# A decoder layer on eight cores: loads, context products, key rotation and the helper engines' work put in another order

### Which function is being tuned?

```python
# x, ctx: (32, 64, 128) float32; 16 heads of 8; 9 feed-forward experts of 256 (1 shared, 8 routed, best 2 taken)
x = x + attn(layernorm(x))                # q, k, v = projections of the normed x
#   per head: state = retention * state + Gamma * outer(v_t, k_t);  y_t = (W_static + state) q_t;  y @ out_w.T + out_b
x = x + xattn(layernorm(x), ctx, ctx, mask)
#   q = rope(ln(x) @ Wq.T); k = rope(ctx @ Wk.T); v = ctx @ Wv.T
#   causal, masked softmax(q k / sqrt(8)) v;  @ Wo.T + bo
x = x + ffn(layernorm(x))                 # gates = sigmoid(xf @ Wg), top 2 normalised
#   (silu(x Ws1) * (x Ws3)) Ws2 + sum over experts of w * (silu(x We1) * (x We3)) We2, over 3
```

### Which lines change?

The loads are reissued in another order and on other queues: kv, without the context's value weights wv, is second on SyncE's queue, wqkv takes its place on ScalarE's queue, and wv travels with outp, whose issue now waits until x has landed. cross and the first third of w_in come ahead of the mask's constants. On TensorE the two products of the context's keys stand ahead of the transposes of the normed x. VectorE rotates the keys straight out of PSUM, and ScalarE's two copies and GpSimd's three operations go. GpSimd makes the scale of q before the low parts of expert weights 1 to 5; one of these comes between the scale and the folds, two after the folds, and two after the third norm's inverse deviations. ScalarE makes four of its eight late high parts before the softmax, two between the two copies of the raw values and two after the table of Silu.

```diff
-HIGH_EARLY = 1
-LOW_EARLY, LOW_ROTATED, LOW_MIDDLE, LOW_BEFORE_NORM = 1, 2, 4, 6
+HIGH_EARLY, HIGH_MIDDLE, HIGH_LATE = 1, 5, 7
+LOW_EARLY, LOW_MIDDLE, LOW_FOLDED, LOW_POOL = 1, 2, 4, 6
-KV = dict(ctxT=TOK, wk=2 * D, wv=D)
-OUTP = dict(w_out_rep=HD * D, w_outT=D, w_static=128)
+KV = dict(ctxT=TOK, wk=2 * D)
+OUTP = dict(wv=D, w_out_rep=HD * D, w_outT=D, w_static=128)
...
             sp.dma_start(x[0][:, :, :], a["x"]).then_inc(loaded["x"], 16)
-            sp.dma_start(wqkv[:, :, :], a["wqkv"]).then_inc(loaded["wqkv"], 16)
+            sp.dma_start(kv[:, :], a["kv"]).then_inc(loaded["kv"], 16)
+            sp.wait_ge(loaded["x"], 16)
             sp.dma_start(outp[:, :], a["outp"]).then_inc(loaded["outp"], 16)
+            sp.dma_start(cross[:, :], a["cross"]).then_inc(loaded["cross"], 16)
...
+            load_w_in(0)
             sp.dma_start(score_bias[0:SEQ, :, :], a["causal"]).then_inc(loaded["causal"], 16)
...
-            pool.wait_ge(loaded["small"], 16)
-            for n, table in enumerate((rope_cos, rope_sin)):
-                pool.wait_ge(k_raw_done, n + 1)
-                pool.tensor_tensor(by_batch(k_parts[:, n]), by_batch(k_raw[:, n]), table.unsqueeze(1).broadcast_to([128, BATCH, SEQ]),
-                                   ALU.mult).then_inc(k_part, 1)
-            pool.wait_ge(k_part, 2)
-            pool.tensor_tensor(k_rope[:, :], k_parts[:, 0], k_parts[:, 1], ALU.add).then_inc(k_rot, 1)
...
             pool.wait_ge(q_rot, NT)
-            low_weights(range(LOW_EARLY, LOW_ROTATED))
             pool.wait_ge(aggr_done[1], NT)
...
-            low_weights(range(LOW_ROTATED, LOW_MIDDLE))
+            low_weights(range(LOW_EARLY, LOW_MIDDLE))
...
-            low_weights(range(LOW_MIDDLE, LOW_BEFORE_NORM))
+            low_weights(range(LOW_MIDDLE, LOW_FOLDED))
 
             for t in range(NT):
                 inv_std(2, t)
+            low_weights(range(LOW_FOLDED, LOW_POOL))
...
             act.dma_start(small[:, :], a["small"]).then_inc(loaded["small"], 16)
-            act.dma_start(kv[:, :], a["kv"]).then_inc(loaded["kv"], 16)
+            act.dma_start(wqkv[:, :, :], a["wqkv"]).then_inc(loaded["wqkv"], 16)
...
-            for n in range(2):
-                act.wait_ge(kctx_mm, n + 1)
-                act.activation(k_raw[:, n], kctx_bank[n], ACT.Copy).then_inc(k_raw_done, 1)
...
-            high_weights(range(HIGH_EARLY, NX))
+            high_weights(range(HIGH_EARLY, HIGH_MIDDLE))
...
-            for j in range(NT):
-                raw_values(j)
+            raw_values(0)
+            high_weights(range(HIGH_MIDDLE, HIGH_LATE))
+            raw_values(1)
 
             act.activation(table_ready[:, 1:2], neg_half[:, :], ACT.Silu)
+            high_weights(range(HIGH_LATE, NX))
...
+            turn_context(0)
+            turn_context(1)
             for t in range(NT):
                 turn_norm(0, t)
-            keep_busy(BUSY["before_v"], bank[7])
+            keep_busy(BUSY["before_v"], bank[2])
...
-            turn_context(0)
-            turn_context(1)
+            pe.wait_ge(loaded["outp"], 16)
             context_values(range(BATCH))
 
-            pe.wait_ge(k_raw_done, 2)
+            pe.wait_ge(k_part, 2)
...
+            dve.wait_ge(loaded["small"], 16)
+            for n, table in enumerate((rope_cos, rope_sin)):
+                dve.wait_ge(kctx_mm, n + 1)
+                dve.tensor_tensor(by_batch(k_parts[:, n]), by_batch(kctx_bank[n]), table.unsqueeze(1).broadcast_to([128, BATCH, SEQ]),
+                                  ALU.mult).then_inc(k_part, 1)
+            dve.wait_ge(k_part, 2)
+            dve.tensor_tensor(k_rope[:, :], k_parts[:, 0], k_parts[:, 1], ALU.add).then_inc(k_rot, 1)
             dve.wait_ge(loaded["mask"], 16)
```

More of the change, by code:

```diff
@@ L85, in build @@
         kvp = columns(kv, KV)
-        ctxT, wk, wv = kvp["ctxT"], kvp["wk"].rearrange("q (n d) -> q n d", n=2), kvp["wv"]
+        ctxT, wk = kvp["ctxT"], kvp["wk"].rearrange("q (n d) -> q n d", n=2)
         wqkv = sb("wqkv", [D, 3, D])
@@ L94, in build @@
         op = columns(outp, OUTP)
+        wv = op["wv"]
         w_out_rep, w_outT, w_static = op["w_out_rep"].rearrange("q (i d) -> q i d", i=HD), op["w_outT"], op["w_static"]
@@ L142, in build @@
         prod = sb("prod", [128, IP, 2, TOK])
-        k_raw = sb("k_raw", [128, 2, TOK])
         k_parts = sb("k_parts", [128, 2, TOK])
@@ L239, in build @@
         kctx_mm = sem("kctx_mm")
-        k_raw_done = sem("k_raw_done")
         k_part = sem("k_part")
@@ L317, in _, with load_w_in @@
             sp.dma_start(x[0][:, :, :], a["x"]).then_inc(loaded["x"], 16)
-            sp.dma_start(wqkv[:, :, :], a["wqkv"]).then_inc(loaded["wqkv"], 16)
+            sp.dma_start(kv[:, :], a["kv"]).then_inc(loaded["kv"], 16)
+            sp.wait_ge(loaded["x"], 16)
             sp.dma_start(outp[:, :], a["outp"]).then_inc(loaded["outp"], 16)
+            sp.dma_start(cross[:, :], a["cross"]).then_inc(loaded["cross"], 16)
+            def load_w_in(n):
+                piece = slice(w_piece * n, w_piece * n + w_piece)
+                sp.dma_start(w_in[:, piece], a["w_in"][:, piece]).then_inc(loaded_w_in[n], 16)
+            load_w_in(0)
             sp.dma_start(score_bias[0:SEQ, :, :], a["causal"]).then_inc(loaded["causal"], 16)
             sp.dma_start(bias_sel[:, :], a["bias_sel"]).then_inc(loaded["bias_sel"], 16)
[L322 to L325, removed]
+            for n in range(1, W_LOADS):
+                load_w_in(n)
             sp.dma_start(w2[:, :, :, :], a["w2"]).then_inc(loaded["w2"], 16)
@@ L787, in up @@
             def up(e):
-                if e < LOW_BEFORE_NORM:
+                if e < LOW_POOL:
                     pe.wait_ge(w_lo_ready, e + 2)
                 else:
-                    pe.wait_ge(late_lo_ready, e - LOW_BEFORE_NORM + 1)
+                    pe.wait_ge(late_lo_ready, e - LOW_POOL + 1)
                 if e == 1:
@@ L1142 @@
         wqkv=by_row_tile(g["L0_attn_Wqkv_w"].reshape(3, D, D)).transpose(2, 0, 1),
-        outp=joined(dict(w_out_rep=np.repeat(w_outT.reshape(HEADS, 1, HD, D), HD, axis=1), w_outT=w_outT, w_static=w_static), OUTP),
+        outp=joined(dict(wv=g["L0_xattn_Wv"].T, w_out_rep=np.repeat(w_outT.reshape(HEADS, 1, HD, D), HD, axis=1), w_outT=w_outT, w_static=w_static), OUTP),
         causal=const["causal"],
@@ L1155 @@
         own = slice(BATCH * c, BATCH * c + BATCH)
-        kv = dict(ctxT=g["ctx_1024"][own].reshape(TOK, D).T, wk=np.stack([wk, wk[:, swap]], axis=1), wv=g["L0_xattn_Wv"].T)
+        kv = dict(ctxT=g["ctx_1024"][own].reshape(TOK, D).T, wk=np.stack([wk, wk[:, swap]], axis=1))
         per_core.append(dict(shared, x=np.ascontiguousarray(g["x"][own].reshape(NT, 128, D).transpose(1, 0, 2)), mask=np.ascontiguousarray(g["mask_BxS2_if1"][own]),
```

### Where does the old version spend its time?

One profiled execution on the slowest core, in us unless ns is written; L12 is line 12 of the kernel. 1 busy time (PEld: TensorE's weight loads), 2 busy tenths in 40 slices (PEclk: granted clock), 3 DMA queues, 4 the chain that ended last, 5 costly groups with the idle time before them and its releaser, 6 DMA issues.

```text
span 60.2 us, 1254 instructions; the slowest of 8 cores (59.0 to 60.2 us)
## 1 busy us (share of the span) xinstructions
PE 51.7 (86%) x447; PEld 41.0 (68%) x447; DVE 40.3 (67%) x110; ACT 29.8 (49%) x72; POOL 26.6 (44%) x42
## 2 busy tenths in 40 slices
PE   4997499986999989388959869999999999999940
PEld 1342187764798934157547339999999999999920
DVE  0745324999990499996495853559997968835750
ACT  0470360699997999999806534224033033032100
POOL 5607560099985457999999520891000000000000
DMA  0699998999999500000000000000000000000002
GB/s 0 162 144 223 282 277 273 324 314 323 302 292 341 201 6 5 5 0 0 11 0 0 0 0 0 0 0 0 0 11 0 0 0 0 0 0 0 0 13 74
DMA packets 1896, 5.39 MB, mean 90 GB/s; under 512 B 355, under 2 KB 1123, under 8 KB 1763
## 3 DMA queue, kind: packets, MB, share of 16 engines
q1 hardware_dynamic: 1597, 4.92, 26.8%
q10 hardware_dynamic: 294, 0.41, 3.4%
HBM read 5.20 MB, written 0.13 MB: 88 GB/s over the span
## 4 chain that ended last, share of the span: by engine, by line
PE 56%; POOL 12%; DMA 10%; DVE 9%; ACT 5%; issue 3%; SPq 1%; POOLq 0%
PE banks L760 22%; PE banks L821 13%; DMA wqkv<-in_wqkv 10%; PE banks L601 7%; POOL w_in_lo L372 6%; PE banks L587 3%; POOL fold L402 2%; ACT w_gamma L452 2%; POOL fold L404 2%; PE banks L562 1%; PE banks L699 1%; DVE q_parts L919 1%; PE banks L707 1%; PE banks L628 1%; POOL q_scale L395 1%
## 5 line engine op out<-in xcount | busy, mean ns | idle before, releaser
L535 ACT ACTIVATE silu<-banks 128x512 f32<-128x512 f32 x9 | 5.4, 600 | 14.0 <-PE banks L760 14.0
L760 PE MATMUL banks<-x_hi,w_in_hi 128*128 128x256 f32 x36 | 10.9, 303 | 0.0
L760 PE MATMUL banks<-x_hi,w_in_lo 128*128 128x256 f32 x36 | 10.1, 281 | 0.0
L760 PE MATMUL banks<-x_lo,w_in_hi 128*128 128x256 f32 x36 | 10.0, 282 | 0.0
L1029 DVE TENSOR_TENSOR hid<-banks,silu 128x512 f32<-128x512 f32 (+1 forms) x10 | 6.3, 635 | 5.0 <-ACT silu L535 3.7
L821 PE MATMUL banks<-w,hid 128*128 128x128 f32 x72 | 9.4, 275 | 0.0
L821 PEld LDWEIGHTS banks<-w,hid 128*128 128x128 f32 x72 | 8.8, 191 | 0.0
L372 POOL TENSOR_TENSOR w_in_lo<-w_in,w_in_hi 128x512 fp32r<-128x512 f32 x6 | 7.5, 1270 | 1.9 <-DVE q_rope L922 1.6
L545 PE MATMUL banks<-const-float32-0.0,zero 128*128 128x512 bf16 x22 | 7.5, 465 | 0.3 <-DVE stats L834 0.3
L760 PEld LDWEIGHTS banks<-x_hi,w_in_hi 128*128 128x128 f32 x36 | 6.8, 189 | 0.1
L760 PEld LDWEIGHTS banks<-x_hi,w_in_lo 128*128 128x128 f32 x36 | 6.8, 190 | 0.0
(11 more groups left out here) (134 smaller groups left out, 95.7 us busy)
## 6 DMA issues: line engine op xcount, KB each, us to landing
w_in<-in_w_in SPq DMA_DIRECT2D x3, 768.0 KB, 10.3
w<-in_w SPq DMA_DIRECT2D x1, 1152.0 KB, 14.6
outp<-in_outp SPq DMA_DIRECT2D x1, 640.0 KB, 8.1
kv<-in_kv ACTq DMA_DIRECT2D x1, 320.0 KB, 6.6
cross<-in_cross SPq DMA_DIRECT2D x1, 224.0 KB, 6.6
wqkv<-in_wqkv SPq DMA_DIRECT2D x1, 192.0 KB, 6.1
x<-in_x SPq DMA_DIRECT2D x1, 128.0 KB, 3.0
out<-x SPq DMA_DIRECT2D x2, 64.0 KB, 1.6
```

Source lines behind the costliest of these rows:

```text
L535: act.activation(silu[:, e % 2], h1_bank[e % 2].rearrange("q (f n) -> q f n", f=FCH), ACT.Silu).then_inc(silu_done, 1)
L760: return mm(dst[:, TOK * f:TOK * f + TOK], w[:, e, which, 128 * f:128 * f + 128], x_part[:, :], start=start, stop=stop, skip_group_check=True)
```

### What were the times without the change?

| What | Value |
|---|---|
| Time, median of 3 runs (lowest to highest) | 61.95 us (61.69 to 62.41) |
| The profiled execution: its time, and its span in the trace | 62.17 us, 60.2 us |
| Spans of the 8 cores | 59.0 to 60.2 us |
| Granted TensorE clock, mean of every core | 1.0 of full speed |
| Busy: PE, DVE, ACT, POOL | 51.7, 40.3, 29.8, 26.6 us |
| x issued at 0.80 us, to landing | 3.0 us |
| Raw-key copies on ScalarE (L443), from 11.44 us | 0.82 us |
| First multiplication by k on VectorE (L884) starts | 9.92 us |
| VectorE idle just before it | 1.95 us |
| Two-token-tile scale of q on GpSimd (L390 to L395) | 23.17 to 24.49 us |
| First two softmax exponentials on ScalarE (L498) start | 24.55 us |
| Eight high parts on ScalarE (L478), from 20.38 us | 4.26 us |
| TensorE in the experts (L760, L821) without a gap, from | 37.38 us |

### Faster or slower?

Faster: a run takes 0.87% less time than it did.

The kernel takes 61.53 us after the change (14 runs, 61.29 to 61.84) against 62.14 us before (14 runs beside them): a ratio of 0.9913, interval 0.9892 to 0.9933, so 0.9% faster. The forecast was 60.65 us, a gain of 1.3 us; about 0.6 us came.

What follows compares the result with a forecast made beforehand. TensorE runs the experts without a gap from 37.38 us, so only their earlier start shortens the kernel. Start +0.6, states -1.0 and softmax -0.9 sum to -1.3 us, so 60.65 us, with a range of 59.7 to 61.6.

Steps and rivals of the forecast that it cites:

- The start: Stretch up to the first product of v: v would start near 8.0 instead of 7.41 us, a loss of 0.6 us.
- v waits for the key products: Start: v waits for the context products (0.88 us), these for kv, estimated at 6.3 us; two transposes and copies follow.
- The rotation of the keys on VectorE: Some 1.2 us, said to fit the 1.95 us that VectorE idled before its first multiplication by k.
- The states: Stretch to the end of the projections: products, copies and GpSimd's rotation leave the chain; a gain of some 1.0 us.
- VectorE's last read with four products of TensorE behind it: States: reads ended at 17.80 us, projections at 19.49; four products after the last read take about 0.5 us.
- The softmax: Stretch around the softmax: low parts no longer hold up scale and folds; together a gain of 0.9 us.
- VectorE's shifts set the pace: Softmax: exponentials can start some 0.7 us earlier, but VectorE's shifts then pace them, which leaves 0.2 us.
- TensorE's wait for the inverted sums would go: Softmax: TensorE's wait of 0.72 us for the inverted sums goes.
- The rival in which kv lands only at 8.6 us: Start loses 2.8 us against gains of 1.9, kernel takes 62.85 us; chance of slower by over 1%: 0.09.
- the experts themselves would not change: From 37.38 us on TensorE runs the experts without a gap, so only their earlier start shortens the kernel.
- The high parts behind the Silu table: High parts moved behind the Silu table were said to just fit before the normed x.

### Why the prediction held in its direction and missed in its size

**Main cause.** The net gain is that of the new order around the softmax, in which GpSimd scales q and folds the row sums before most of its low parts: with this order alone the kernel took 61.38 us against 62.10 before (a ratio of 0.9879), about as much as the whole change brings (0.9913). The two key products ahead of v cost at the start more than they and the rotation on VectorE bring back in the states. With the new loads and the softmax order, but the products and the rotation left in their old places, v began at 6.17 to 7.07 us instead of 7.68 to 8.10, the stretch from v to the query products was 12.2 instead of 11.7 us, and the kernel took 61.17 us against 62.17 (0.9863). These starts and stretches carry the finding; the intervals of the ratios (0.9815 to 0.9912 there, 0.9892 to 0.9933 for the whole change) still overlap.

**The start: forecast a loss of 0.6 us, measured 0.69.** The step was that v waits for the key products, and these for the load of kv. It held on the slowest core: kv landed at 6.35 us (6.3 was forecast) and v began at 8.10 instead of 7.41. But the slowest core of the kernel before was a late one, where v waited for wqkv: its eight cores began v between 6.15 and 7.41 us. On the median core v came about 1.05 us later (6.8 to 7.85). The time counts the slowest core, so a part of this loss didn't show, which was luck: the forecast didn't count on it. The rotation of the keys on VectorE took 1.5 us (1.2 was forecast) and fitted, as forecast, into its wait for the first multiplication by k.

**The states: forecast a gain of 1.0 us, measured 0.50.** This is the step that failed most, a term that was mis-sized. It was worked out from VectorE's last read with four products of TensorE behind it, 0.5 us. VectorE's last read ended at 18.44 us, which would have put the end of the projections near 18.95; they ended at 19.69. TensorE takes the projections in order, and what held it was GpSimd: its products of the third states began as soon as VectorE had scanned them, the second ended at 18.03 us, and behind it TensorE still had 12 weight loads and passes, 1.42 us, to make, with those for VectorE's last read at their end. ScalarE lost its two copies and GpSimd its rotation, as forecast, but GpSimd then only waited for VectorE's scans (5.7 us in three waits). That GpSimd is what held the states is read from these waits; no run took its products away.

**The softmax: forecast a gain of 0.9 us, measured 0.64.** Scale, exponentials and folds came earlier as forecast, and VectorE's shifts set the pace from the second piece on: the first exponential began at 24.06 instead of 24.55 us, but the third at 26.52 instead of 26.50 us. As the query products themselves began 0.19 us later, that is a gain of 0.17 us within this stretch; 0.2 was forecast. The step that failed here is that TensorE's wait for the inverted sums would go. It shrank from 0.72 to 0.24 us, because the copy that widens the sums now fell beside a low part on GpSimd and took 1.32 us. With two of GpSimd's low parts moved away from it the copy took 0.21 us on all eight cores, and the stretch from the query products to the experts was 15.75 us instead of 16.06: 0.96 us below the kernel before, about what was forecast for this stretch. That kernel didn't get faster, though: the two other low parts that it moved fell beside VectorE's work on the gates, and its experts took 22.95 us instead of 21.87.

**The copy and GpSimd.** On the changed kernel's slowest core the copy started 0.03 us after GpSimd's low part and ended 0.09 us after it; the second copy (31.09 to 31.48 us) ended 0.08 us after the next low part. The two widening copies of the kernel before ended 0.08 us after a GpSimd instruction too, so their 0.50 and 0.39 us already held waiting (0.21 and 0.23 us without GpSimd). The Trainium skill says in "SBUF — State Buffer", section "Who interferes with whom", that VectorE in a two-port mode, which a copy can enter, and GpSimd share a pair of ports, and that whoever comes first holds it for the whole instruction. The trace agrees: 0.21 us alone, up to 1.34 us behind a low part of 1.27.

**The sum.** The terms +0.69, -0.50 and -0.64 give -0.45 us on the slowest core (expert start 36.30 to 35.85), while the medians of the times differ by 0.61; the traces, one execution of each kernel, don't show where the other 0.16 comes from. The forecast of +0.6, -1.0 and -0.9 was off by 0.85 us: 0.5 in the states, 0.26 in the softmax, 0.1 at the start. The rival in which kv lands only at 8.6 us did not come about: it landed at 6.35. (Its loss of 2.8 us is 2.9 by the forecast's own terms, 0.6 and the 2.3 between 6.3 and 8.6.) That the experts themselves would not change held: 21.88 and 21.87 us. The high parts behind the Silu table did fit: they ended at 34.48 us and the normed x was turned at 34.75.

### What carries over to other kernels?

When work is moved ahead of the first step of a long chain, its whole length is paid at once, while what it frees later is worth only the distance to the next engine that ends last; work that out for each engine, not just for the one that is freed. Before GpSimd work is moved into a gap, look at what VectorE does in that gap: a copy of 0.21 us and a gate operation of 0.17 us each took as long as a whole GpSimd instruction here, and moving the GpSimd work away from the one put it beside the other. With eight cores, read the starts of all cores before and after, since the slowest one may have been late for a load and hides a loss on the others.

### What did the runs show of the hardware?

- A VectorE copy of 128x128 took 0.21 us alone and 1.30 to 1.34 us when it started 0.02 to 0.05 us behind a GpSimd subtraction of 1.27; on another core of the same execution it started 0.01 us behind one, took 0.21 us, and GpSimd's two instructions took 2.57 instead of 2.51 us. One kernel so has cores with and cores without the wait. Of 48 cores in six executions 31 had it, and about 0.01 us between the two starts decided which.
- The copy is not the only one: beside the same subtraction a VectorE operation on 128x16 that started 0.06 us behind it took 1.25 us (0.17 without it), and one on 128x128 that started while it ran took 1.03 (0.29 without), while a reciprocal on 128x16 beside it took 0.25 us as ever.
- The same loads land at different times on the cores. In one execution of the kernel before, v began between 6.15 and 7.41 us; with the new loads, and v not behind the products, between 6.17 and 7.07. What makes a core late was not tried.
